# An LSTM with 128 steps: bias load, opening zeros, and the last 49 steps of the lead of x

## What was changed

The host repeats the bias over the 32 sequences, and it is loaded by one plain transfer, the first of SyncE's queue. The first load of x holds five steps instead of eight; the other three follow the weights. The last opened bank is multiplied with zeros thirteen times instead of once. The mean of the first eight steps of x is taken after the gates of step 0. The last 56 steps are written out on TensorE, and from step 79 on each step does eleven units of the x product instead of twelve, so that the lead shrinks from five steps to one at the end.

```diff
--- before.py
+++ after.py
@@ -16,7 +16,8 @@
     RMAX = bass.bass_isa.ReduceOp.max
 
     P, T, XC = xT.shape
-    NS, G = bias.shape
+    G = bias.shape[1]
+    NS = 4
     B = P // NS
     KC = XC // B
     HS = G // 4
@@ -33,6 +34,10 @@
     NXA = NA // XM
     PIECE = 1024
     NP = KC * W // PIECE
+    XU = 3 * KC
+    SPREAD = (AHEAD - 1) * XU
+    TAIL = 7 * U
+    OPEN = 13
     halves = [slice(0, HS // 2), slice(HS // 2, HS)]
     TINY = 2.0 ** -48
     EXPONENT = 0x7F800000
@@ -86,6 +91,7 @@
         h0_loaded = sem("h0_loaded")
         bias_loaded = sem("bias_loaded")
         w_loaded = [[sem(f"w{n}_loaded{kc}") for kc in range(KC)] for n in "xh"]
+        x_first = sem("x_first")
         x_loaded = [sem(f"x_loaded{n}") for n in range(NX)]
         stored = [sem(f"stored{i}") for i in range(YS // C)]
 
@@ -139,12 +145,14 @@
                 sp.dma_start(out[:, bass.ds(it * U + u, C), :],
                              y[:, u % YS:u % YS + C, :]).then_inc(stored[u % YS // C], 16)
 
-            load_x(0)
+            sp.dma_start(bias_raw[:, :], bias).then_inc(bias_loaded, 16)
+            sp.dma_start(x_all[:, 0:AHEAD * XC], xT[:, 0:AHEAD, :]).then_inc(x_first, 16)
             for n in range(2):
                 for kc in range(KC):
                     sp.dma_start(w32[n][:, kc * W:(kc + 1) * W], (wx, wh)[n][:, kc, :]).then_inc(w_loaded[n][kc], 16)
                 if n == 0:
                     sp.dma_start(hT[:, :], h0T).then_inc(h0_loaded, 16)
+            sp.dma_start(x_all[:, AHEAD * XC:XM * XC], xT[:, AHEAD:XM, :]).then_inc(x_loaded[0], 16)
             for n in range(1, NX):
                 load_x(n)
             with sp.Fori(1, NI) as it:
@@ -169,12 +177,17 @@
                     mm = product_kc(u, stationary, moving, cols, kc, last)
                 return mm
 
-            def x_part(t, u):
-                pe.wait_ge(seeded, t + 1)
-                pe.wait_ge(xs_lo, split_count(t))
-                product(u, x_hi, w_hi[0], u * XC, False)
-                product(u, x_hi, w_lo[0], u * XC, False)
-                product(u, x_lo, w_hi[0], u * XC, False)
+            def x_part(t, u, first=0, count=XU):
+                if first == 0:
+                    pe.wait_ge(seeded, t + 1)
+                    pe.wait_ge(xs_lo, split_count(t))
+                for i in range(first, first + count):
+                    if i < KC:
+                        product_kc(u, x_hi, w_hi[0], u * XC, i, False)
+                    elif i < 2 * KC:
+                        product_kc(u, x_hi, w_lo[0], u * XC, i - KC, False)
+                    else:
+                        product_kc(u, x_lo, w_hi[0], u * XC, i - 2 * KC, False)
 
             def h_part(t, u):
                 for kc in range(KC):
@@ -188,12 +201,14 @@
 
             pe.wait_ge(zeros_set, 1)
             for i in range(U):
-                for j in range(NS):
-                    mm = pe.matmul(z[i][j * B:(j + 1) * B, :], zeros[:, 0:B], zeros[:, 0:G], start=True, stop=True)
+
+                for k in range(OPEN if i == U - 1 else 1):
+                    for j in range(NS):
+                        mm = pe.matmul(z[i][j * B:(j + 1) * B, :], zeros[:, 0:B], zeros[:, 0:G], start=True, stop=True)
                 mm.then_inc(opened, 1)
 
 
-            pe.wait_ge(x_loaded[0], 16)
+            pe.wait_ge(x_first, 16)
             for kc in range(KC):
                 pe.wait_ge(w_loaded[0][kc], 16)
                 for t in range(AHEAD):
@@ -208,6 +223,7 @@
                         pe.wait_ge(w_loaded[1][kc], 16)
                         mm = product_kc(0, hT, w32[1], 0, kc, True)
                     mm.then_inc(z_done, 1)
+                    pe.wait_ge(x_loaded[0], 16)
                 elif t < N32:
                     pe.wait_ge(hT_ready, t)
                     product(t % U, hT, w32[1], 0, True).then_inc(z_done, 1)
@@ -224,19 +240,21 @@
                         pe.wait_ge(w_hi_ready[0], NP)
                         pe.wait_ge(w_lo_ready[0], NP)
                     x_part(t + AHEAD, (t + AHEAD) % U)
-            with pe.Fori(NA // U, NI - 1) as it:
+            with pe.Fori(NA // U, NI - TAIL // U) as it:
                 for u in range(U):
                     h_part(it * U + u, u)
                     x_part(it * U + u + AHEAD, (u + AHEAD) % U)
-            for u in range(U):
-                h_part(T - U + u, u)
-                if u + AHEAD < U:
-                    x_part(T - U + u + AHEAD, u + AHEAD)
+
+            done = XU * (T - TAIL + AHEAD)
+            for t in range(T - TAIL, T):
+                h_part(t, t % U)
+                for i in range(XU if t < T - 1 - SPREAD else XU - 1):
+                    if done < XU * T:
+                        x_part(done // XU, done // XU % U, done % XU, 1)
+                        done += 1
 
         @block.scalar
         def _(act):
-            for j in range(NS):
-                act.dma_start(bias_raw[j * B:(j + 1) * B, :], bias[j, :].partition_broadcast(B)).then_inc(bias_loaded, 16)
             act.wait_ge(zeros_set, 1)
             nc.scalar.activation(warm[:, :], zeros[:, 0:1], ACT.Sigmoid)
 
@@ -255,18 +273,19 @@
                 nc.scalar.activation(z[u][:, :], bias_raw[:, :], ACT.Copy, scale=scale).then_inc(seeded, 1)
 
             def x_mean(n):
-                if n > 0:
+                if n == 0:
+                    act.wait_ge(x_first, 16)
+                else:
 
                     act.wait_ge(x_magn_ready, n)
                 act.wait_ge(x_loaded[n], 16)
                 nc.scalar.activation(x_abs[:, :], x_all[:, n * XM * XC:(n + 1) * XM * XC], ACT.Abs,
                                      scale=1.0 / (XM * XC), accum_out=x_magn[:, n:n + 1]).then_inc(x_magn_ready, 1)
 
-            act.wait_ge(bias_loaded, 16 * NS)
+            act.wait_ge(bias_loaded, 16)
             for i in range(N32):
                 act.wait_ge(opened, i + 1)
                 seed(i, 1.0)
-            x_mean(0)
             for kc in range(KC):
 
                 act.wait_ge(w_loaded[1][kc], 16)
@@ -280,7 +299,7 @@
                 gates(t, t % U, 1.0 if t < N32 else unscale_reg)
                 act.wait_ge(o_ready, t + 1)
                 if t == 0:
-                    for n in range(1, NXA):
+                    for n in range(NXA):
                         x_mean(n)
                     act.wait_ge(wh_magn_ready, KC)
                 if 1 <= t < 5:
@@ -486,12 +505,13 @@
 
     wx, wh = (np.asarray(w).reshape(NS, KC, 32, 4, NS, HS).transpose(0, 2, 1, 4, 3, 5).reshape(P, KC, NS * 4 * HS)
               for w in (L0_cond_Wx, L0_cond_Wh))
+    bias = np.asarray(L0_cond_b).reshape(4, NS, HS).transpose(1, 0, 2).reshape(NS, 1, 4 * HS)
     arrays = {
         "xT": x.reshape(B, T, NS, KC, 32).transpose(2, 4, 1, 3, 0).reshape(P, T, KC * B),
         "h0T": np.asarray(cond_1024).reshape(B, NS, KC, 32).transpose(1, 3, 2, 0).reshape(P, KC * B),
         "wx": wx,
         "wh": wh,
-        "bias": np.asarray(L0_cond_b).reshape(4, NS, HS).transpose(1, 0, 2).reshape(NS, 4 * HS),
+        "bias": np.broadcast_to(bias, (NS, B, 4 * HS)).reshape(P, 4 * HS),
     }
     arrays = {f"in_{k}": np.ascontiguousarray(v) for k, v in arrays.items()}
     nc = bacc.Bacc("TRN2", target_bir_lowering=False, num_devices=1)
```

## The computation

```python
xz = jnp.einsum('ntd,dk->ntk', x, Wx) + b          # x (32, 128, 512), Wx (512, 2048)
c0 = jnp.zeros_like(h0)
def step(carry, xz_t):
    prev_h, prev_c = carry
    z = xz_t + prev_h @ Wh                          # Wh (512, 2048)
    ai, af, ao, ag = jnp.split(z, 4, axis=1)
    i, f, o = sigmoid(ai), sigmoid(af), sigmoid(ao)
    g = jnp.tanh(ag)
    next_c = f * prev_c + i * g
    next_h = o * jnp.tanh(next_c)
    return ((next_h, next_c), next_h)
return x + scan(step, (h0, c0), xz)
```

## Where the time went without the edit

| what | value |
|---|---|
| median of 3 runs | 710.57 us (710.54 to 710.63) |
| profiled execution: its time, its span | 710.01 us, 708.2 us |
| PE (TensorE matmul) busy | 687.1 us, 97% |
| DVE (VectorE) busy | 418.2 us, 59% |
| ACT (ScalarE) busy | 253.2 us, 36% |
| granted TensorE clock, mean | 0.986 of full |
| chain that ended last | PE 97%, DVE 1%, DMA 1% |

### Its profile

How to read it: one execution, slowest core, us unless ns; L and a number is a source line. 1 busy time by engine, 2 the same in 40 slices (tenths; PEclk the granted TensorE clock), 3 DMA queues, 4 the chain that set the end, 5 groups by cost and what they waited for, 6 DMA issues and landing times.

```text
span 708.2 us, 28913 instructions
## 1 busy us (share of the span) xinstructions
PE 687.1 (97%) x12096; PEld 365.3 (52%) x12096; DVE 418.2 (59%) x1830; ACT 253.2 (36%) x818; POOL 1.6 (0%) x8
## 2 busy tenths in 40 slices
PE   6999999999999999999999999999999999999974
PEld 1334555555555555555555555555555555555531
DVE  4787566655655566565555556555565655656544
ACT  3466762333333233332323333233333323333211
POOL 0000000000000000000000000000000000000000
PEclk8999999999999999999999999999999999999987
DMA  9950000000000000000000000000000000000000
GB/s 333 411 233 17 11 17 18 10 18 18 10 16 15 15 7 15 15 7 15 15 13 9 15 15 7 15 15 7 15 15 15 7 15 15 7 15 15 17 10 16
DMA packets 13046, 26.05 MB, mean 37 GB/s; under 512 B 1488, under 2 KB 9808, under 8 KB 11984
## 3 DMA queue, kind: packets, MB, share of 16 engines
q1 hardware_dynamic: 12816, 25.24, 9.6%
q10 hardware_dynamic: 192, 0.26, 0.1%
HBM read 17.10 MB, written 8.39 MB: 36 GB/s over the span
## 4 chain that ended last, share of the span: by engine, by line
PE 97%; DVE 1%; DMA 1%; ACT 0%; ACTq 0%; issue 0%; DVEq 0%
PE z L162 97%; DMA bias_raw<-in_bias 1%; ACT ifo L245 0%; DVE c L382 0%; DVE hT_hi L405 0%; DVE c L375 0%; DVE cT L385 0%; ACTq L239 0%; DVE ig L378 0%; DVE oT L387 0%; ACT z L255 0%; DVE hT_lo L411 0%; DVE hT L407 0%; DVEq L43 0%; DVEq L404 0%
## 5 line engine op out<-in xcount | busy, mean ns | idle before, releaser
L375 DVE TENSOR_TENSOR c<-ifo,c 128x128 f32<-128x128 f32 x128 | 37.5, 293 | 250.8 <-ACT ifo L245 250.8
L245 ACT ACTIVATE ifo<-z 128x256 f32<-128x256 f32 x128 | 49.3, 385 | 341.5 <-PE z L162 341.5
L162 PE MATMUL z<-wh_hi,hT_hi 128*32 128x512 f16 x1936 | 127.8, 381 | 9.0 <-DVE hT_hi L405 9.0
L162 PE MATMUL z<-wh_lo,hT_hi 128*32 128x512 f16 x1936 | 129.1, 384 | 0.0
L162 PE MATMUL z<-wh_hi,hT_lo 128*32 128x512 f16 x1936 | 128.9, 383 | 0.0
L162 PE MATMUL z<-wx_hi,x_hi 128*32 128x512 f16 x1936 | 127.0, 379 | 0.0
L162 PE MATMUL z<-wx_hi,x_lo 128*32 128x512 f16 x1936 | 127.0, 379 | 0.0
L162 PE MATMUL z<-wx_lo,x_hi 128*32 128x512 f16 x1936 | 127.0, 379 | 0.0
L162 PEld LDWEIGHTS z<-wh_hi,hT_hi 128*32 128x32 f16 x1936 | 57.3, 97 | 58.0 <-DVE hT_hi L405 13.1
L252 ACT ACTIVATE tanhcT<-cT 128x64 f32<-128x64 f32 x256 | 51.5, 248 | 94.0 <-DVE cT L385 94.0
L162 PEld LDWEIGHTS z<-wh_hi,hT_lo 128*32 128x32 f16 x1936 | 58.7, 98 | 48.0 <-issue 2.7
(11 more groups left out here) (48 smaller groups left out, 358.3 us busy)
## 6 DMA issues: line engine op xcount, KB each, us to landing
x_all<-in_xT SPq DMA_DIRECT2D x16, 512.0 KB, 18.2
out_y<-y SPq DMA_DIRECT2D x64, 128.0 KB, 1.7
wx<-in_wx SPq DMA_DIRECT2D x4, 1024.0 KB, 11.1
wh<-in_wh SPq DMA_DIRECT2D x4, 1024.0 KB, 18.9
bias_raw<-in_bias ACTq DMA_DIRECT2D x4, 64.0 KB, 6.4
hT<-in_h0T SPq DMA_DIRECT2D x1, 64.0 KB, 13.3
```

Of the source, the lines that this page charges most:

```text
L162: mm = pe.matmul(z[u][j * B:(j + 1) * B, :], stationary[:, cols + kc * B:cols + (kc + 1) * B], moving[:, kc * W + j * G:kc * W + (j + 1) * ...
L245: nc.scalar.activation(ifo[:, 0:2 * HS], z[u][:, 0:2 * HS], ACT.Sigmoid, scale=unscale).then_inc(if_ready, 1)
L375: nc.vector.tensor_tensor(c[:, :], ifo[:, HS:2 * HS], c[:, :], ALU.mult).then_inc(fc_ready, 1)
```

## Measured

The edit saved 2.7% of the run time.

The kernel after the change takes 692.3 us (median of 4 runs, 690.86 to 692.67) against 710.6 us before; the ratio is 0.9734, with a 95% interval of 0.9716 to 0.9752. The prediction was 692.2 us.

The account below looks back on a forecast made before the run. The prediction took TensorE, busy 97% of the span, to bound the kernel. From 710.6 us it took 14.3 us for the end and 4.2 us for the start, giving 692.1 us; it forecast 692.2 us, range 690.0 to 696.0.

Parts of the forecast that it names:

- the end: From 678.10 us, the last four recurrent steps: giving every last gap eleven units was to save 14.3 us.
- four open gaps of 2.22 us: Last four steps: no x product is left, so TensorE pauses 2.22 us four times, 8.9 us in all.
- slow h parts: Last four h parts: 15.8 us together, against 10.4 us at the full clock; 5.4 us to save.
- The sum: End of the kernel: 8.9 us of gaps plus 5.4 us of slow h parts, 14.3 us.
- just over the gap of 2.22 us: Last gaps: eleven units last 2.37 us, so TensorE should stay busy and at full clock to its last product.
- The side that the prediction feared: Running steps: eleven units miss the gate chain by 0.4 us in each of 48 steps; 19 us back, 711 us; slower 0.02.
- The start: Before and during the first real products: about 4 us to save, entered in the sum as 4.2 us.
- the earlier first product: Start: with the bias first and 0.2 MB less ahead of the weights, it begins at about 8.8 us, not 10.29: 1.5 us.
- 2.85 us for the clock: Start: 5.7 us at the half clock, until about 16.0 us, cost 2.85 us, to be saved.
- a few tenths lost to VectorE: Near 47 us: VectorE's weight splitting has little slack, so a few tenths of a us may be lost.
- The zeros were to pay for the half clock: Start: the longer run of zeros should pay for the 2.85 us that the half clock cost.

## Looking back

### Why the prediction was right

The main cause of the gain is the end. TensorE, which is busy for 97% of the span before, had nothing to do during four gate chains once the x products had run out, and in three of the four h parts behind those pauses its granted clock averaged 0.62 to 0.65 (in the second half of the first of them it was 0.50). With the lead melting by a unit a step the same products fill those gaps, and TensorE's work from step 7 to its last product has no gap that the profile shows. From step 7 to the end of the span it is 633.8 us before and 619.9 us after: 13.8 us of the 17.7 us by which the two spans differ (708.2 and 690.5 us). With the new end on the old start the kernel took 695.6 us, and that part of it again 620.0 us. Writing the last 56 steps out on TensorE did not shorten them by itself: a step with twelve units lasts 5.18 us in the loop before (561.34 to 566.52 us) and as long in the written-out part of a run that melts the lead later (562.75 to 567.93 us).

- The end was put at 14.3 us: 8.9 us for four open gaps of 2.22 us and 5.4 us for slow h parts. Both causes are real. With the gaps kept but filled with dummy products the kernel took 700.9 us, and each of the last h parts 2.80 us instead of up to 4.49 us. By that run the clock was 4.6 us of the 13.8 us and the open chains 9.3 us. The prediction divided the two otherwise because it compared h parts that stand alone with products that follow each other: alone an h part lasts 2.80 us, in a stream 12 x 0.216 = 2.59 us, and these 0.2 us belong to the open chain, not to the clock. That moves 0.8 us from one term to the other and leaves their sum as it was. The Trainium skill, page "TensorE: Matmul & The Clock Gate", section "Step-by-step: what each phase is for", says that the drain of one matmul overlaps the filling of the next; the trace agrees, with those 0.2 us at the end of every isolated h part. The 4.6 us are those of one execution: one of its four isolated h parts ran at the full clock, and how many do in other executions no trace shows.

- The sum was 0.5 us too high for another reason. The prediction said that eleven units, 2.37 us, are "just over the gap of 2.22 us", as if 0.15 us were to spare, and so that PE stays busy to its last product. That step was wrong in size. The gap is counted from the end of the drain; what has to be filled runs from the last slot of one h part to the first of the next, and that is a step less an h part: 4.96 - 2.59 = 2.37 us in the running steps, 5.02 - 2.59 = 2.43 us in the seven steps from 120 on. So eleven units just fill the chain in the running steps and leave about 0.06 us open in each of the last seven, 0.4 us of the missing 0.5. With ten units a step, melting twice as fast, no step became shorter (still 4.96 and 5.02 us), and the kernel took 697.35 us. The side that the prediction feared, uncovered time in each of the 48 steps, was therefore closer than it said. That the running steps before showed no wait settled only that twelve units are enough; that eleven are too, with next to nothing to spare, was luck.

- The start was put at 4.2 us, of which 1.5 us for the earlier first product, 2.85 us for the clock, and a few tenths lost to VectorE. By the traces: the first product comes at 8.58 us instead of 10.29, 1.7 us; from it to the first h product it is 17.2 us instead of 19.9, 2.7 us; and 0.7 us go to new waits: the second h product starts 7.24 instead of 6.86 us after the first, behind VectorE's weight splitting, which keeps step 0's gates until 31.07 us, and the first fp16 x product starts 10.61 instead of 10.31 us after that, behind the last piece of the split. With a later 0.1 us regained this makes the 3.9 us measured. The 1.7 us are one execution's: in four profiled executions with the new order of loads the first product came at 8.31, 8.54, 8.58 and 9.61 us.

- The zeros were to pay for the half clock, and in the traces they do. From the first product to the first h product it is 17.2 us in each of the three profiled executions with the long run of zeros, and 19.05 to 19.87 us in the three without it. With only one round of zeros on the last bank the kernel took 693.6 us in the median, 691.7 to 695.5 us over six runs. In the profiled execution the first real products ran at a granted clock of 0.50 until about 15 us and lost 2.7 us by it. The worth of the zeros in the median, 1.3 us, is not separated from the scatter of the times. No run put the bias, the order of the loads or the mean of x back alone, so how the 3.9 us divide between them and the zeros is read from the traces and not tested.

- The median, 692.3 us, lies within 0.1 us of the forecast. That is closer than the terms were, and the last tenths are luck. The end was put 0.5 us too high and the start 0.3 us; against that, the forecast started from the median of before, 710.6 us, while the profiled execution took 710.01 us, and the traces account for 17.7 us from there.

### What to carry to other kernels

When independent work runs ahead of a recurrence, spend the lead over many steps, so that each step keeps just enough of it to cover the dependent chain; a lead used up at full rate leaves its last chains bare. Measure what a chain needs in slots, from the last matmul issued to the first of the next, and not from where the profile draws the end of the last one. Once the step is as long as the chain, taking more work out of it shortens nothing: here a step of ten units lasted as long as one of eleven.

### What was not expected of the hardware

- Executions of one kernel differ by how the clock behaves around pauses. Of the four isolated h parts before, one ran at the full clock (2.80 us) and three did not. Eleven runs of the kernel before, on the chip of the experiments, spread from 707.31 to 712.21 us, with mean granted clocks of 0.984 to 0.993; with the last gaps filled, four runs lay within 0.74 us. That the pauses make the whole spread is not shown: with ten units a step, and no long pause at the end, four runs spread over 3.0 us.
- The clock rose behind products of zeros alone: in the trace after TensorE had done nothing else since 1.45 us when, at 6.47 us, the loads went from one group every 0.43 us to 28 in 1.40 us.
- The column of the granted clock can miss a stretch. With the new end on the old start it says 1.00 for 10 to 15 us, while the weight loads in it stand 0.85 us apart until 13.80 us and 0.43 us apart from 14.45 us on. In the kernel after it says 1.00 for 0 to 5 us, while the loads of the zeros stand 0.43 us apart until 6.12 us. Here the spacing was the better witness.
- The same gate chain was 0.06 us longer from step 120 on, where ScalarE and VectorE run code that is written out, than in the loop before (steps of 5.02 and 4.96 us); why was not looked into.
